# Routed expert tiles: down projections six tiles behind the up projections in place of four, and row positions loaded without bounds checks

**Profiler page.** One profiled execution on the slowest core, in us unless ns is written; L12 is line 12 of the kernel. 1 busy time (PEld: TensorE's weight loads), 2 busy tenths in 40 slices (PEclk: granted clock), 3 DMA queues, 4 the chain that ended last, 5 costly groups with the idle time before them and its releaser, 6 DMA issues.

```text
span 910.0 us, 22265 instructions
## 1 busy us (share of the span) xinstructions
PE 774.5 (85%) x8123; PEld 468.7 (52%) x8123; DVE 545.7 (60%) x1174; ACT 397.6 (44%) x679; POOL 337.5 (37%) x498
## 2 busy tenths in 40 slices
PE   3788997798789988888897978988988988898976
PEld 2444554454445555443454646655665665455534
DVE  5666776678778887875657674222322332267757
ACT  3235565456456555555646413333333433332221
POOL 5132335565685445533132320111111111266662
PEclk9889999899999999999999999999999999999988
DMA  4653554445545444444122135776666667443542
GB/s 145 176 184 116 148 159 141 152 144 145 164 138 147 138 125 140 127 121 148 54 73 89 47 102 124 134 119 157 137 147 134 127 142 138 109 117 90 196 125 81
DMA packets 164219, 118.27 MB, mean 130 GB/s; under 512 B 108434, under 2 KB 143506, under 8 KB 164116
## 3 DMA queue, kind: packets, MB, share of 16 engines
q1 hardware_dynamic: 146548, 82.44, 36.7%
q0 software_dynamic: 9552, 26.10, 9.1%
q10 hardware_dynamic: 8016, 8.33, 2.9%
HBM read 52.78 MB, written 38.14 MB: 100 GB/s over the span
## 4 chain that ended last, share of the span: by engine, by line
PE 43%; DVE 18%; DMA 11%; issue 10%; ACT 7%; SPq 5%; another core or an unknown queue 3%; POOL 2%; ACTq 1%; DVEq 0%; POOLq 0%
PE ps_st L1805 10%; PE ps_m L1820 5%; PE ps_st L1422 5%; DMA kv<-p 5%; PE ps_st L1064 4%; DVE mx L956 4%; PE ps_o L1114 4%; PE ps_m L1138 4%; PE ps_m L1204 2%; DMA arena<-ffn_dram 2%; PE ps_st L1082 2%; ACT p L775 2%; DVE qk L1698 2%; DVE xr L1710 2%
## 5 line engine op out<-in xcount | busy, mean ns | idle before, releaser
L956 DVE TENSOR_REDUCE mx<-ps_st 128x4 f32<-128x1024 f32 x128 | 155.6, 1217 | 45.8 <-PE ps_st L1082 29.2
L775 ACT ACTIVATE p<-ps_st 128x1024 f32<-128x1024 f32 x128 | 131.1, 1024 | 87.7 <-PE ps_st L1098 68.5
L1805 PE MATMUL ps_st<-fwh,p 128*128 x568 | 141.5, 319 | 9.5 <-issue 9.3
L1561 POOL DMA_DIRECT2D sorted_out<-p x71 | 38.6, 543 | 223.6 <-ACT p L1610 219.4
L1805 PE MATMUL ps_st<-fwl,p 128*128 x284 | 90.5, 319 | 0.0
L1064 PE MATMUL ps_st<-maskq,identb 64*64 64x512 bf16 x512 | 53.9, 411 | 37.0 <-DVE mx L956 29.9
L1354 POOL DMA_INDIRECT expert_rows<-hrow,slot x64 | 64.9, 1015 | 45.1 <-DVE slot L1345 28.3
L1805 PEld LDWEIGHTS ps_st<-fwh,p 128*128 128x128 f16 x568 | 56.4, 99 | 45.7 <-issue 20.0
L1733 DVE TENSOR_TENSOR qk<-ps_st,vx 128x352 f32<-128x352 f32 x35 | 18.4, 525 | 94.8 <-PE ps_st L1805 94.8
L1422 PE MATMUL ps_st<-q,arena 128*128 128x512 f16 x264 | 64.8, 402 | 8.9 <-DVE qk L1698 6.2
L1610 ACT ACTIVATE p<-ps_m 128x256 f32<-128x256 f32 x71 | 27.3, 384 | 100.4 <-PE ps_m L1820 100.4
(11 more groups left out here) (236 smaller groups left out, 1744.2 us busy)
## 6 DMA issues: line engine op xcount, KB each, us to landing
arena<-ffn_dram SPq DMA_DIRECT2D x20, 544.0 KB
sorted_out<-p POOLq DMA_DIRECT2D x71, 128.0 KB, 2.9
qk_scratch<-arena SPq DMA_DIRECT2D x32, 256.0 KB, 2.6
qk<-qk_scratch SPq DMA_DIRECT2D x44, 128.0 KB, 3.0
xr<-x_dram SPq DMA_DIRECT2D x8, 512.0 KB, 4.3
arena<-ctx_dram SPq DMA_DIRECT2D x16, 256.0 KB
hT_dram<-hT ACTq DMA_DIRECT2D x16, 256.0 KB
out_dram<-xr SPq DMA_DIRECT2D x16, 256.0 KB
```

Of the source, the lines that this page charges most:

```text
L775: eng.activation(expo[n % 4][:, :, :], ps_st[pair["T", n]][:, :].rearrange("p (h q) -> p h q", h=4), ACT.Exp, scale=SCALE).then_inc(s_e, 1)
L956: eng.tensor_reduce(mx[b % 2][:, qt, :].rearrange("p (h g j) -> p h g j", h=2, g=HG)[:, :, hg, :], ps_st[pair["S", 8 * b + n]][:, :].rearr ...
L1561: eng.dma_start(sorted_out[k * P:(k + 1) * P, :], ys[k % 3][:, :]).then_inc(r_st[k % 3], 16)
L1805: last = mm(o[:, 0:INTER], xgT[k % NXG][:, xl, dc, :], (fwh, fwl)[wl][:, bass.ds(e, 1), w0 + dc * INTER:w0 + (dc + 1) * INTER], start=dc = ...
```

**Timings so far.**

| what | value |
|---|---|
| time before, median of 3 | 911.83 us (905.26 to 915.93) |
| profiled execution, its own time | 912.25 us |
| span of its trace | 910.0 us |
| PE busy | 774.5 us, 85% of the span |
| PE weight loads (beside the matmuls) | 468.7 us, 52% |
| DVE busy | 545.7 us, 60% |
| ACT busy | 397.6 us, 44% |
| POOL busy | 337.5 us, 37% |
| DMA, mean rate | 130 GB/s |

**Reference program.**

```python
def _L0_ffn_ref(x, gate_w, experts_gate_up, experts_down, shared_gate_w, shared_up_w, shared_down_w, shared_expert_gate_w):
    x_flat = x.reshape(Bx * Tx, H)                      # 4096 x 256
    scores = jax.nn.softmax(x_flat @ gate_w.T, axis=-1)  # 8 experts
    _, topk_ids = jax.lax.top_k(scores, NUM_EXPERTS_PER_TOK)  # 2
    in_topk = jax.nn.one_hot(topk_ids, E, dtype=x.dtype).sum(axis=1)
    w = scores * in_topk
    gu = jnp.einsum('nh,eih->nei', x_flat, experts_gate_up)
    g, u = (gu[..., :I], gu[..., I:])                   # I = 352
    h = jax.nn.silu(g) * u
    expert_out = jnp.einsum('nei,ehi->neh', h, experts_down)
    out = jnp.einsum('neh,ne->nh', expert_out, w)
    shared = jax.nn.silu(x_flat @ shared_gate_w.T) * (x_flat @ shared_up_w.T) @ shared_down_w.T
    shared_weight = jax.nn.sigmoid(x_flat @ shared_expert_gate_w.T)
    return (out + shared_weight * shared).reshape(Bx, Tx, H)
x = x + attention(layernorm(x), ctx, mask)
x = x + _L0_ffn_ref(layernorm(x), ...)
```

**Modification.**

`LATER` goes from 4 to 6 (in the orders of TensorE and ScalarE), the tail behind the loop is written out for two more tiles, and the register loads of the row positions leave out the run-time bounds checks. The buffers stay as many as they were.

```diff
@@ -1441,7 +1441,7 @@
     if True:
         NGB = 5
-        NXG, NHR, NHT, LATER = 4, 2, 4, 4
+        NXG, NHR, NHT, LATER = 4, 2, 4, 6
@@ -1516,7 +1516,8 @@
                 if k not in spots:
                     n = min(8, NTILE - k)
                     _, found = nc.values_load_multi_w_load_instructions(
-                        rowmap[0:1, k:k + n], engines=[mybir.EngineType.SP], min_val=0, max_val=XROWS - P)
+                        rowmap[0:1, k:k + n], engines=[mybir.EngineType.SP], min_val=0, max_val=XROWS - P,
+                        skip_runtime_bounds_check_because="row() bounds every entry by the last tile of its expert's region")
                     spots.update(zip(range(k, k + n), found))
                 return spots.pop(k)
@@ -1826,8 +1827,10 @@
                 tile_up(k)
                 if k >= LATER:
                     tile_down(k - LATER)
+            tile_down(NTILE - 6)
+            tile_down(NTILE - 5)
+            up(BEFORE, (0,))
             tile_down(NTILE - 4)
-            up(BEFORE, (0,))
             tile_down(NTILE - 3)
             up(BEFORE, (1,))
             tile_down(NTILE - 2)
```

**After the run.** Change in run time: -4.0%.

| what | before | after |
|---|---|---|
| time, median | 908.55 us (901.93 to 915.93) | 869.82 us (865.79 to 873.62) |
| profiled execution, its own time | 912.25 us | 873.62 us |
| span of its trace | 910.0 us | 871.4 us |

The median before is now of four runs. The ratio is 0.9596, 95% interval 0.9508 to 0.9684: the change takes 4.0% off, where about 1.7% was forecast. A second measurement, on the chip of the last two experiments, gave 0.957 (0.951 to 0.963). All ratios here are taken from fast runs alone, so they are not the exact quotients of the medians beside them, and the profiled execution of the kernel before is one of its slower ones.

What follows compares the result with a forecast made beforehand. TensorE was taken to bound the 71 routed tiles, between about 544 and 791 us. Sum: 911.8 - 19.1 (turned activations) + 2 (rows of x) + 1.5 (clock) = about 896 us, range 888 to 906 us.

Steps and rivals of the forecast that it cites:

- two tiles of distance clear the waits for turned pairs: Routed tiles: about 6.5 us more between split and down projection exceeds the longest wait of 2.4 us, clearing all 19.1 us.
- a wait was priced at its idle time: Routed tiles, ahead of down projections: removing 19.1 us of TensorE's waits for turned activations takes 19.1 us off the kernel.
- the 9.3 us of waits for issue: Routed tiles, ahead of the up projections: TensorE's waits for issue, 9.3 us, stay.
- 1.5 us of lost clock: TensorE, when busier, may be granted a little less clock: 1 to 2 us more, 1.5 in the sum.
- the checks were put off the path and sized by one row: SyncE's row-position loads: dropping checks saves up to 1.2 us in each of nine bursts, off the path, giving only slack.
- The forecast of 2 us of such waits: Routed tiles: transposed rows of x, which held TensorE 0.2 us, may hold it some 2 us as tiles come faster.
- no cost elsewhere: TensorE gets no added work: the same 71 down projections are done, in another order.

Runs made afterwards that it cites:

- the last two experiments: Changed kernel rerun unedited (867.35 us, ratio 0.957), and changed kernel with run-time bounds checks put back (878.09 us, ratio 0.9688), on one chip.

**Why the gain was over twice the forecast.**

**Main cause.** TensorE, which sets the pace in the routed stage, no longer stands still ahead of its down projections. The changed kernel took 869.82 us. With one thing added to it, that TensorE waits again where it used to wait and for the same pair of tiles, it took 905.55 us against 905.34 us of the kernel before, ratio 0.9992 (0.9951 to 1.0033): nothing was left of the gain. An estimated 2.8 us of that time come from one added wait in the tail that stands earlier than the old one. With six tiles of distance and the checks kept the ratios were 0.9669 and 0.9688; with four tiles and the checks dropped, 0.9989.

**Right: two tiles of distance clear the waits for turned pairs.** They fell from 19.1 to 0.9 us. One tile more would have done most of it: at five tiles 2.4 us were left, and the kernel took 876.2 us.

**Wrong, the step that failed: a wait was priced at its idle time.** The forecast took 19.1 us off for 19.1 us of waits for turned pairs, held the 9.3 us of waits for issue to be fixed, and set 1.5 us of lost clock against the gain. But the waits for turned pairs fell by 18.2 us and the stage of the routed tiles became 34.4 us shorter. (The two traces differ by 38.6 us; 3.7 us of that lie ahead of the stage, in code that the change leaves as it was.) The parts of the 34.4 us, from the two traces:

| part | before | after | gain |
|---|---|---|---|
| TensorE idle in the stage (length less busy) | 28.7 us | 5.6 us | 23.1 us |
| TensorE busy with the same 1516 matmuls | 217.6 us | 206.3 us | 11.3 us |

The parts differ from trace to trace, so a second comparison is worth having. The kernel with four tiles of distance and only the checks dropped (902.47 us, 15.9 us of waits for turned pairs) had this stage:

```profile
541.40:781.90 240.50, 213.24 (x1517) 146.27 (x1515) 73.49 (x150) 88.91 (x212) 37.61 (x70) 0.99 0.70 136
```

From there to the changed kernel's 211.9 us are 28.6 us, 21.7 us of idle time and 6.9 us of busy time, for 15.0 us less of waits for turned pairs. The factor, 1.9, is the same as 34.4 to 18.2. The parts are these.

- *Waits that follow from waits.* Ahead of the up projections TensorE also waited for issue, 9.3 us, and 3.1 us after; with the old waits put back it was 9.3 us again. Most of these small waits were thus no fixed cost. In TensorE's timeline of the kernel before, such a gap comes one down projection after 13 of the 15 waits for a turned pair, 4.9 us in all; the other 15 gaps, 4.4 us, stand elsewhere. One of the 13, as start, duration, and in brackets the idle time ahead:

```profile
601.98 0.28 PE L1820 MATMUL ps_m<-fwh,kv 128*128 x1 [1.50 <-DMA kv<-p]
...
603.75 0.32 PE L1805 MATMUL ps_st<-fwh,p 128*128 x1 [0.62 <-issue]
```

  The new tile's expert number is read into a register of TensorE's own instruction stream. That this reading gets no lead when the stream has just been held up would fit the 13 gaps, but it was not tried by itself, and why the other gaps fell is open.

```profile
600.00:602.00 2.00, 0.50 (x5) 0.13 (x2) 0.99 (x2) 0.49 (x2) 0.00 (x0) 1.00 0.63 102
602.00:604.00 2.00, 1.38 (x11) 1.03 (x12) 0.00 (x0) 0.38 (x1) 0.16 (x1) 0.98 0.80 159
604.00:606.00 2.00, 2.00 (x9) 1.01 (x8) 0.00 (x0) 0.42 (x2) 0.39 (x1) 0.50 0.88 205
606.00:608.00 2.00, 2.00 (x13) 1.31 (x12) 0.60 (x2) 0.45 (x2) 0.00 (x0) 0.66 0.00 0
608.00:610.00 2.00, 2.00 (x17) 1.36 (x14) 0.39 (x1) 1.08 (x3) 0.54 (x1) 1.00 0.29 66
```

  At half clock 9 matmuls run in 2 us, at full clock 17. Summed over such stretches of the stage (length times one less the granted clock), the four falls cost 6.8 us. How many there are differs from trace to trace, so 6.8 us is the share of this one: the kernel with only the checks dropped had one fall (1.7 us), that with the waits put back three (5.1 us), and those with five or six tiles of distance and no added wait none. The Trainium skill, "TensorE: Matmul & The Clock Gate", section "What's actually happening", says that half clock is the state of rest, and that a monitor sets the clock by how busy the array has been of late. The rows above agree: in the two stretches ahead of this fall TensorE was busy for 0.50 and 1.38 of 2.00 us.

- *The overlap lost at each stop.* What is left of the busy time, 11.3 - 6.8 = 4.5 us, fits the matmuls at which TensorE stopped. The profile gives a down matmul 272 ns, but in a row they start 109 ns apart (the nine of one tile between 571.20 and 572.07 us; two of another are shown below), so each overlaps the next by 0.16 us:

```profile
L1820 PE MATMUL ps_m<-fwl,awl x54: 272/272/273, 555.4 to 774.7; 128*128 x54
```

```profile
602.09 0.27 PE L1820 MATMUL ps_m<-fwl,kv 128*128 x1
602.20 0.38 PE L1820 MATMUL ps_m<-fwh,kv 128*128 x2
```

  At a wait this overlap is missing, so the wait costs about 0.16 us more than its idle time. The waits named in the stage fell from 44 to 12, which gives an estimate of 32 x 0.16 = 5.1 us from these rows. The Trainium skill, "TensorE: Matmul & The Clock Gate", section "Single matmul latency", gives a fixed part of 166 ns per matmul at full clock, beside the time for its columns. The trace's 163 ns is close to it, but the profile measures the starts of matmuls and models their ends. So the border between idle and busy time rests on a model, and the 34.4 us do not.

**Wrong: the checks were put off the path and sized by one row.** The forecast gave the dropped checks nothing in its sum, and took 1.2 us from each burst of SyncE's queue, by the register operations alone. The gap between the end of a pair's transpose and the next load of x, where eight positions are read, is, with six tiles of distance and the checks kept (start, duration):

```profile
674.68 1.33 SPq L1529 DMA_TRANSPOSE hl<-p  x1
680.14 2.53 SPq L1510 DMA_TRANSPOSE p<-expert_rows  x2
```

and in the changed kernel

```profile
668.68 1.33 SPq L1530 DMA_TRANSPOSE hl<-p  x1
672.19 2.56 SPq L1510 DMA_TRANSPOSE p<-expert_rows  x2
```

That is 680.14 - 676.01 = 4.13 us against 672.19 - 670.01 = 2.18 us, so eight checks hold the queue for about 2 us. With four tiles of distance that was worth nothing (ratio 0.9989), for the waits for turned pairs kept TensorE slow enough for the rows of x to arrive: it waited for them for only 0.2 us in the kernel before, checks and all, at 246.3 / 71 = 3.5 us per tile. With six tiles of distance TensorE needs 211.9 / 71 = 3.0 us per tile, and the late rows of x become the next limit: on one chip the kernel took 878.09 us with the checks and 867.35 us without, with 6.3 and 1.0 us of waits for rows of x. The forecast of 2 us of such waits after the change came near (1.0 us), but by luck: the checks, which it gave no worth, kept it from being 6.3 us. Between the traces of these two kernels the stage differs by 12.1 us: 7.3 us of idle time, 5.3 us of it the waits for rows of x, and 4.8 us of busy time. How the rest of it comes from those waits was not tried by itself.

**Right: no cost elsewhere.** TensorE's work behind the stage took 118.4 us in place of 118.9 us, and the transposes, although they land later (median 4.9 in place of 4.5 us), held TensorE up for only 0.9 us.

**What to carry to other kernels.**

Price a wait of a pipelined matmul engine in a tight loop above its idle time: here 18 us less of waits for one DMA came with 6 us less of small waits and 11 us less of busy time, so the stage gained nearly twice what the row of that wait showed. Read the granted clock in stretches of 2 us around the waits before forecasting that a busier engine will be slowed. And when the largest wait goes, ask what arrives only just in time at the new pace: a change that is worth nothing alone, as the dropped checks here, can be worth over 1% behind it.

**What was not expected of the hardware.**

The granted clock of TensorE fell to half after waits of 1.5 to 2.4 us, with matmuls in between (four times in one stage of 246 us, in the trace of the kernel before). Eight bounds checks on a queue's registers took about 2 us together, 0.25 us each, though the register operation that the trace names shows 0.147 us: between the transposes on either side the queue stood 4.13 us with the checks and 2.18 us without. Transposes of a pair landed 0.4 us later by the median when they were issued more densely (DMA share 0.83 in place of 0.66).
